# A perceiver block on one core: the Gelus of the expert stage by single PSUM banks in a ring of five, and its rounds written out

### What is the reference?

```python
xn = rms_norm(x, gamma_x)
se = rms_norm(slot_embeds, gamma_slot)
logits = jnp.einsum('bsd,etd->bset', xn, se)
dispatch = jax.nn.softmax(logits, axis=1)
slots = jnp.einsum('bsd,bset->betd', xn, dispatch)
h = jax.nn.gelu(slots @ w1, approximate=False)
processed = h @ w2
combine = jax.nn.softmax(logits.reshape(b, s, e * t), axis=-1)
out = jnp.einsum('bnd,bsn->bsd', processed.reshape(b, e * t, d), combine)
```

### What does the change do?

The Gelu is split into four, one a bank, and `hidden` writes into a ring of five banks (the four of before and bank 6). The four matmuls of a group wait together until all but the last of the group before have been through their Gelu. Bank 6 held the logits and the turned matrices; those now go through banks 4 and 5, the logits are copied once to `l_sb` by ScalarE, and the logits with slots on the rows come from four transposes of that copy in place of four matmuls. The order within a round is new on all engines, and all rounds but those of GpSimd are written out (`moe_turns`), with no loop. VectorE does the same operations in a new order; its part of the diff is left out.

```diff
-        MISC, TURN = bank[5], bank[6]
+        l_sb = sb("l_sb", [P, SLOTS])
+        MISC = bank[5]
+        RING = bank[0:4] + [bank[6]]
+
+
+        def moe_slot(g, k, b):
+
+            return BG * (NK * g + k) + b
...
         def moe_pe(pe):
             def norm_T(g):
+                at_least(pe, "m_dsub", g)
                 pe.wait_ge(s["m_xr"], g + 1)
+                pe.transpose(MISC[:, 0:P], xr[:], ident[:]).then_inc(s["m_xrT_mm"], 1)
+
+            def logits(g):
                 at_least(pe, "x_upd", 2 * G + g - 3)
-                pe.transpose(KVB[:, 0:P], xr[:], ident[:]).then_inc(s["m_xrT_mm"], 1)
-
-            def logits_T(g, par):
+                pe.wait_ge(s["m_xrT"], g + 1)
+                pe.matmul(KVB[:, :], xrT[:, g % 2], seT[:], start=True, stop=True).then_inc(s["m_lg_mm"], 1)
+
+            def logits_T(g):
                 at_least(pe, "m_dT", g)
-                pe.wait_ge(s["m_xrT"], g + 1)
+                pe.wait_ge(s["m_lg_sb"], g + 1)
                 for k in range(NK):
-                    mm = pe.matmul(MISC[:, k * P:(k + 1) * P], seT[:, k * P:(k + 1) * P], xrT[:, par], start=True, stop=True)
+                    mm = pe.transpose(MISC[:, k * P:(k + 1) * P], l_sb[:, k * P:(k + 1) * P], ident[:])
                 mm.then_inc(s["m_lgT_mm"], 1)
 
-            def logits(g, par, turned):
-                pe.wait_ge(s["m_xrT"], g + 1)
-                at_least(pe, "m_cT", g)
-                if turned:
-                    pe.wait_ge(s["m_chT"], g - 2)
-                pe.matmul(TURN[:, :], xrT[:, par], seT[:], start=True, stop=True).then_inc(s["m_lg_mm"], 1)
-
-            def x_w1(g, par):
-                pe.wait_ge(s["m_dsub"], g + 1)
-                pe.matmul(MISC[:, :], xrT[:, par], w1[:], start=True, stop=True).then_inc(s["m_xw_mm"], 1)
+            def x_w1(g):
+                pe.wait_ge(s["m_xrT"], min(g + 2, G))
+                if g + 1 == G:
+                    pe.wait_ge(s["m_dsub"], G)
+                pe.matmul(MISC[:, :], xrT[:, g % 2], w1[:], start=True, stop=True).then_inc(s["m_xw_mm"], 1)
...
-            def hidden(g, par, k):
+            def hidden(g, k):
 
                 if k == 0:
-                    for done in ("m_dT", "m_cT", "m_xw"):
-                        pe.wait_ge(s[done], g + 1)
-                at_least(pe, "m_h", NK * g + k)
+                    pe.wait_ge(s["m_dT"], g + 1)
+                    pe.wait_ge(s["m_xw"], g + 1)
+                at_least(pe, "m_h", moe_slot(g, k, BG - 1) - len(RING) + 1)
                 for b in range(BG):
                     own = slice(b * S, (b + 1) * S)
-                    mm = pe.matmul(bank[b][:, :], disp[own, par, k * P:(k + 1) * P], xw[own, par], start=True, stop=True)
-                mm.then_inc(s["m_h_mm"], 1)
-
-            def combine(g, par, k):
-                pe.wait_ge(s["m_h"], NK * g + k + 1)
+                    n = moe_slot(g, k, b)
+                    pe.matmul(RING[n % len(RING)][:, :], disp[own, g % 2, k * P:(k + 1) * P], xw[own, g % 2],
+                              start=True, stop=True).then_inc(s["m_h_mm"], 1)
+
+            def combine(g, k):
+                pe.wait_ge(s["m_h"], moe_slot(g, k + 1, 0))
                 if k == 0:
+                    pe.wait_ge(s["m_cT"], g + 1)
                     at_least(pe, "m_ch", g)
...
+            def turn_ch(g):
+                pe.wait_ge(s["m_xw"], min(g + 3, G))
+                pe.wait_ge(s["m_ch"], g + 1)
+                for j in range(KH):
+                    mm = pe.transpose(MISC[:, j * P:(j + 1) * P], ch[:, j * P:(j + 1) * P], ident[:])
+                mm.then_inc(s["m_chT_mm"], 1)
...
-            def body(g, par, near):
+            def body(g, near):
                 now, nxt, prev = near(0), near(1), near(-1)
                 if now:
-                    hidden(g, par, 0)
-                if prev:
-                    combine(g - 1, 1 - par, 3)
+                    hidden(g, 0)
                 if nxt:
-                    x_w1(g + 1, 1 - par)
+                    x_w1(g + 1)
+                if near(2):
+                    logits(g + 2)
+                if prev:
+                    turn_ch(g - 1)
+                if now:
+                    hidden(g, 1)
+                    combine(g, 0)
+                if nxt:
                     turn_comb(g + 1)
-                if prev:
-                    turn_ch(g - 1, nxt)
                 if now:
-                    hidden(g, par, 1)
-                    combine(g, par, 0)
-                if prev:
-                    project_out(g - 1)
-                if now:
-                    hidden(g, par, 2)
-                    combine(g, par, 1)
+                    hidden(g, 2)
+                    combine(g, 1)
                 if nxt:
                     turn_disp(g + 1)
+                if now:
+                    hidden(g, 3)
+                if prev:
+                    project_out(g - 1)
                 if near(2):
-                    logits(g + 2, par, prev)
+                    logits_T(g + 2)
                 if now:
-                    hidden(g, par, 3)
-                    combine(g, par, 2)
-                if near(2):
-                    logits_T(g + 2, par)
+                    combine(g, 2)
+                    combine(g, 3)
                 if near(3):
                     norm_T(g + 3)
...
-            pipeline(pe, body, 3, 1)
+            moe_turns(body)
+
+        def moe_turns(body):
+            for g in range(-4, G + 1):
+                body(g, lambda k: 0 <= g + k < G)
...
-            def exps(g):
+                nc.scalar.activation(xrT[:, g % 2], MISC[:, 0:P], ACT.Copy, bias=0.0, scale=gam_x[:, 0:1]).then_inc(s["m_xrT"], 1)
+
+            def logits_copy(g):
+                act.wait_ge(s["m_lg_mm"], g + 1)
+                at_least(act, "m_cmax", g)
+                at_least(act, "m_lgT_mm", g)
+                at_least(act, "m_c", g)
+                nc.scalar.copy(l_sb[:], KVB[:, :]).then_inc(s["m_lg_sb"], 1)
...
             def gelu(g, k):
-
-                act.wait_ge(s["m_h_mm"], NK * g + k + 1)
                 at_least(act, "m_ch_mm", NK * g + k - 1)
-                nc.scalar.activation(h_act[:, k % 2].rearrange("p b n -> p (b n)"), scores_ps[:].rearrange("p b n -> p (b n)"),
-                                     ACT.Gelu).then_inc(s["m_h"], 1)
-
-            def body(g, par, near):
+                for b in range(BG):
+                    n = moe_slot(g, k, b)
+                    act.wait_ge(s["m_h_mm"], n + 1)
+                    nc.scalar.activation(h_act[:, k % 2, b], RING[n % len(RING)][:, :], ACT.Gelu).then_inc(s["m_h"], 1)
+
+            def body(g, near):
                 if near(1):
-                    exps(g + 1)
+                    comb_exp(g + 1)
+                if near(2):
+                    norm_T(g + 2)
+                if near(1):
+                    disp_exp(g + 1)
                 if near(0):
-                    for k in range(NK):
+                    gelu(g, 0)
+                if near(2):
+                    logits_copy(g + 2)
+                if near(0):
+                    for k in range(1, NK):
                         gelu(g, k)
-                if near(3):
-                    norm_T(g + 3, 1 - par)
-
-            pipeline(act, body, 3, 1)
+
+            moe_turns(body)
...
```

More of the change, by code:

```diff
@@ L121, in perceiver @@
             f_dn_mm x_moved fw_r identb_sb m_clip se_clip c_gbs xkeep f_r f_r2
-            m_xw""".split()
+            m_xw m_lg_sb""".split()
         s = {n: sem(n) for n in names}
@@ L1018, in x_w1 @@
-            def x_w1(g, par):
-                pe.wait_ge(s["m_dsub"], g + 1)
-                pe.matmul(MISC[:, :], xrT[:, par], w1[:], start=True, stop=True).then_inc(s["m_xw_mm"], 1)
+            def x_w1(g):
[3 more added lines that the diff above has]
+                pe.matmul(MISC[:, :], xrT[:, g % 2], w1[:], start=True, stop=True).then_inc(s["m_xw_mm"], 1)
             def turn_comb(g):
+                pe.wait_ge(s["m_lg_sb"], min(g + 2, G))
@@ L1023, in turn_comb @@
                 pe.wait_ge(s["m_c"], g + 1)
                 for k in range(NK):
-                    mm = pe.transpose(TURN[:, k * P:(k + 1) * P], comb[:, k * P:(k + 1) * P], ident[:])
+                    mm = pe.transpose(KVB[:, k * P:(k + 1) * P], comb[:, k * P:(k + 1) * P], ident[:])
                 mm.then_inc(s["m_cT_mm"], 1)
[L1028 to L1034, removed]
@@ L1036, in turn_disp @@
             def turn_disp(g):
+                at_least(pe, "m_chT", g - 1)
                 pe.wait_ge(s["m_d"], g + 1)
-                pe.wait_ge(s["m_xw"], g + 1)
                 for k in range(NK):
@@ L1056, in combine @@
+            def combine(g, k):
+                pe.wait_ge(s["m_h"], moe_slot(g, k + 1, 0))
                 if k == 0:
+                    pe.wait_ge(s["m_cT"], g + 1)
                     at_least(pe, "m_ch", g)
                 for b in range(BG):
```

(151 more changed lines are left out.)

### What does the profiler show before the change?

The page is one execution under the profiler, slowest core; times in us unless marked ns, Lnnn a source line. Parts: engine busy times, 40 slices in busy tenths (PEclk is TensorE's granted clock), DMA queues, the critical chain, the costliest instruction groups (busy, mean ns, idle before and its releaser), DMA issues. The chain is left out here.

```text
span 1066.6 us, 28728 instructions
## 1 busy us (share of the span) xinstructions
PE 904.3 (85%) x8490; PEld 599.5 (56%) x8490; DVE 708.6 (66%) x2031; ACT 714.6 (67%) x1845; POOL 350.0 (33%) x814
## 2 busy tenths in 40 slices
PE   6999999997788757898988887899999999784443
PEld 5777777775677632333333332677777777452111
DVE  3777777775788555545455541577777777587886
ACT  4888888884354425767676674588888888433555
POOL 2444444443666420001010000244454544431110
PEclk9999999998899888999999999799999999755555
DMA  6111111110000000000000000111111110000000
GB/s 209 37 34 34 35 34 39 34 34 11 2 0 0 1 1 1 1 1 0 0 0 0 0 1 1 31 35 34 35 37 35 34 34 21 1 1 0 1 20 20
DMA packets 23543, 22.70 MB, mean 21 GB/s; under 512 B 2241, under 2 KB 22849, under 8 KB 23377
## 3 DMA queue, kind: packets, MB, share of 16 engines
q1 hardware_dynamic: 23504, 22.22, 6.7%
HBM read 21.16 MB, written 1.05 MB: 21 GB/s over the span
## 5 line engine op out<-in xcount | busy, mean ns | idle before, releaser
L443 ACT ACTIVATE probs<-scores_ps,neg_max 128x257 f32<-128x257 f32 x512 | 238.1, 477 | 23.3 <-DVE neg_max L519 23.2
L519 DVE TENSOR_REDUCE neg_max<-scores_ps 128x1 f32<-128x257 f32 x512 | 183.4, 416 | 27.1 <-PE scores_ps L287 24.7
L1125 ACT ACTIVATE probs<-scores_ps 128x2048 f32<-128x2048 f32 x64 | 120.2, 1878 | 80.2 <-PE scores_ps L1051 80.0
L294 PE MATMUL bank<-cols_first,probs 128*128 128x128 f32 x1024 | 143.7, 277 | 1.3 <-DVE x_all L562 0.7
L223 POOL TENSOR_SCALAR veps<-mv 128x1 f32<-128x1 f32 x96 | 21.4, 223 | 342.8 <-DVE mv L217 342.8
L294 PEld LDWEIGHTS bank<-cols_first,probs 128*128 128x128 f32 x1024 | 115.0, 141 | 20.0 <-issue 17.1
L443 ACT ACTIVATION_READ_ACCUMULATOR probs<-scores_ps,neg_max 128x1 f32 x512 | 104.9, 205 | 0.0
L287 PE MATMUL scores_ps<-kT,q_bd 32*128 32x257 f32 x1024 | 93.2, 434 | 4.6 <-ACT probs L443 4.6
L1051 PE MATMUL scores_ps<-xw,disp 32*128 32x512 f32 x512 | 78.2, 682 | 19.3 <-ACT probs L1125 19.3
L1059 PE MATMUL bank<-probs,combT 128*32 128x512 f32 x512 | 72.4, 640 | 1.0 <-ACT probs L1125 1.0
L652 POOL TENSOR_TENSOR vl_bd<-vl,last_mask 16x512 f32<-16x512 f32 x32 | 40.3, 1258 | 94.9 <-PE bank L332 94.9
(11 more groups left out here) (219 smaller groups left out, 2027.7 us busy)
## 6 DMA issues: line engine op xcount, KB each, us to landing
ctxT<-in_ctx_main SPq DMA_DIRECT2D x128, 128.0 KB, 2.0
cols_last<-in_cols_last SPq DMA_DIRECT2D x1, 1057.0 KB, 9.9
x_all<-in_x SPq DMA_DIRECT2D x1, 960.0 KB, 7.1
cols_moe<-in_cols_moe SPq DMA_DIRECT2D x1, 769.0 KB, 6.5
cols_self<-in_cols_self SPq DMA_DIRECT2D x1, 646.0 KB, 8.2
out_x<-x_all SPq DMA_DIRECT2D x1, 512.0 KB, 2.9
out_x<-x_all SPq DMA_DIRECT2D x1, 384.0 KB, 2.6
cols_first<-in_cols_first SPq DMA_DIRECT2D x1, 371.0 KB, 3.0
```

What stands on the lines that cost most here:

```text
L294: mm = pe.transpose(PTB[k][:, c * P:(c + 1) * P], probs[:, b, c, k * P:(k + 1) * P], ident[:])
L443: nc.scalar.activation(probs[:, b, c, :], bank[c][:, 0:KM + 1], ACT.Exp, bias=neg_max[:, b, c:c + 1], scale=1.0, accum_out=row_sum[:, b, c ...
L519: dve.tensor_reduce(neg_max[:, b, c:c + 1], bank[c][:, 0:KM + 1], AX.X, ALU.max, negate=True).then_inc(s["mx_sb"], 1)
L1125: nc.scalar.activation(h_act[:, k % 2].rearrange("p b n -> p (b n)"), scores_ps[:].rearrange("p b n -> p (b n)"), ACT.Gelu).then_inc(s["m_ ...
```

### How long did it take before?

| what | value |
|---|---|
| time, median of three runs | 1068.31 us (1064.76 to 1072.68) |
| profiled execution, its time | 1068.42 us |
| profiled execution, its span | 1066.6 us |
| mean granted TensorE clock | 0.899 of full speed |
| busy over the span: PE, DVE, ACT, POOL | 85%, 66%, 67%, 33% |
| 400 to 580 us (inside the expert stage): PE, DVE, ACT busy of 180 us | 155.43, 91.35, 120.64 us |
| granted clock in that stretch | 0.94 |
| first Gelu of the expert stage starts | 395.86 us |
| last Gelu of the expert stage starts | 658.20 us |

### Did it help?

New time over old: 0.9736, so faster.

The changed kernel takes 1039.98 us (median of four runs, 1038.4 to 1040.53) against 1067.05 us for the kernel before in the same comparison: a ratio of 0.9736, with a 95% interval of 0.9695 to 0.9777 (the two medians alone give 0.9746).

What follows compares the result with a forecast made beforehand. The prediction took a ring between TensorE and ScalarE to bound the expert stage. Split and ring left a round at about 16.3 us, writing out the loop gave 12 us, a longer start took back 1 to 2: 1057 us, 1045 to 1075.

Steps and rivals of the forecast that it cites:

- A ring between two engines bounds the stage: Expert stage: matmuls start only when a 1.88 us Gelu ends and take 1.14 us; ScalarE idles 1.26 us.
- the rival that the prediction named: TensorE, in order behind bank copies, misses the third Gelu's end: about 1095 us; slower by over 1% had 0.10.
- The split alone is a draw: Even expert round: four Gelus cost 0.60 us more a group, shorter gaps give it back; about 16.3 us, as before.
- the third group: Third gap of a round, 1.64 us with the logits ahead of it: claimed to lose another 0.4 us.
- work without a gap behind the fourth Gelu: End of a round on ScalarE: two table loads of 1.28 us, a copy and two exponentials, claimed without idle time.
- Every second round is long because of the loop: Expert rounds in the loop: some 1.7 us more every second round, the first 4.4; writing out should remove 12 us.
- The one round of 20.6 us that the prediction also gave to the loop: Where the loop begins: 4.91 us idle before a Gelu, the round 4.4 us longer, counted in the loop's 12 us.
- A longer start takes back 1 to 2 us: Start of the expert stage: logits, copy, transposes in a row and one round more cost 1 to 2 us.

### Why was the prediction right in direction and wrong in size?

**The main cause.** The ring's fifth bank brings most of the gain. With four banks in place of five and all else of the change kept, the kernel took 1060.66 us against 1039.98: 20.7 us. The gap in front of a group of Gelus grew by 0.49 us (0.78 to 1.27; 0.30 to 0.79 where the copy of the logits fills a part), three times in each round, and 3 x 0.49 us in 15 rounds is 22 us. The second cause is TensorE's clock. In the kernel before it fell to its lower level at the turn of nearly every second round; idle matmuls that keep TensorE busy there, put into the kernel before, brought 8.9 us (1058.45 against 1067.33). The changed kernel has the clock at 1.00 from its third round on without them, and so from 435 to 605 us have both variants of it with four banks (with the Gelu split and with one Gelu a group): it isn't the ring that holds the clock up but the rest of the change, and of that rest the written-out rounds don't do it by themselves (1068.48 us, the clock still falling).

**The sum, by steps.** From before at 1067.33 us: the new order, the copied logits and the written-out rounds with one Gelu a group give 1056.16 us (11.2 less, of which keeping the clock up is worth 8.9 by the idle matmuls, so some 2 us are left for the order); splitting the Gelu over four banks without a fifth gives 1060.66 (4.5 more); the fifth bank gives 1039.98 (20.7 less). A split without the spare bank costs time; it pays only by what the spare bank lets start sooner. The 2 us of the order are a difference of two differences, and a net figure: with one Gelu a group the changed kernel has gaps of 1.40 us where the kernel before has 1.26, some 6 us over the 15 rounds, and a start of the stage that is 3.3 us longer. So the order as such is worth more than 2 us; no run took it apart.

**"A ring between two engines bounds the stage": right.** In the kernel before the Gelu ended, the next matmuls started 0.05 us later, and ScalarE stood idle for 1.26 us. The changed kernel still waits there, 0.78 us a group; the rival that the prediction named, that TensorE would come too late and the 1.26 us stay, did not come about.

**"The split alone is a draw": wrong, and this is the step that failed in the sum.** It priced a Gelu of 512 elements at 0.62 us, the busy time of the exponential of that size, and so four at 2.48 us against 1.88, which ate all that the ring gave. The mechanism was right; the term was mis-sized. A Gelu of one bank shows 0.603 us, but in a row the starts lie 0.49 us apart and four take 2.06 us: the split costs 0.18 us a group and not 0.60. The gap shrinks by 0.48 us, one start-to-start step, and not by 0.62. With these numbers a round changes by -0.30 in two of its groups (2.06 + 0.78 against 1.88 + 1.26), -0.68 in the third, where the logits no longer stand ahead of the matmuls (3.52 became 2.84), and -0.17 from the last group to the next round (6.45 became 6.28): -1.45 us, from 16.26 to the 14.81 that the trace shows, and 22 us over 15 rounds where the prediction had none. Of the 1.45 us the split and the ring make 0.90 (0.30 in each of three groups); 0.38 in the third group, which the prediction had as 0.4, and the 0.17 are the order's, some 8 us over the 15 rounds. The prediction had no term for the 0.17: it took ScalarE to work without a gap behind the fourth Gelu, where it stood idle for 0.29 us ahead of a copy (513.24 us in the kernel before).

The Trainium skill, "ScalarE: Activation LUTs", section "What ACT_TABLE_LOAD costs", states that an activation with immediate scale and bias takes 186 ns and 0.833 ns an element, and that back-to-back activations overlap by about 93 ns. By that page a bank's Gelu would take an estimated 612 ns with starts 519 ns apart, and four an estimated 2.17 us; this trace is near it and a little below, with 603 ns, 0.49 us and 2.06 us, and the sums here go by the trace.

**"Every second round is long because of the loop": wrong cause, nearly right size.** The prediction gave 12 us to the loop because the long rounds seemed to come with its period (its own figures, five rounds at 1.7 us and one at 4.4, make 12.9). Written out and otherwise unchanged, the kernel before took 1068.48 us (ratio 1.0005), with 17.86 and 16.26 us rounds in turn as before. The long rounds are TensorE at half speed: the same eight matmuls took 2.09 us in them and 1.14 us in the others, behind two idle stretches of 1.04 and 1.03 us, with the granted clock at 0.72 from 517.5 to 521.5 us. Idle stretches as long were followed by full speed at other turns (1.03 and 1.03 us at 551.97 and 553.63), so why it was nearly every second turn stays open; that shortening them to 0.59 us brought the 8.9 us is measured. The size was read from the long rounds themselves, so it came near (12 us against 8.9) although the cause was wrong. A period of two was no sign of a loop of two, and the trace of before already spoke against it: the loop holds the third to the twelfth round, but the second and the thirteenth (from 412.10 and 602.24 us) are long too, and the ninth and tenth (from 535.44 and 551.70 us) are both short. The Trainium skill, "TensorE: Matmul & The Clock Gate", section "A second HAM failure mode: psum-queue depth-cycling", describes, of a bf16 kernel, a clock that goes back and forth between its two levels because TensorE idles shortly and often between groups of matmuls; the trace of before, in float32, agrees, with stretches at 1.00, 0.72, 0.96 and 1.00 one after another. The one round of 20.6 us that the prediction also gave to the loop (412.10 to 432.73 us) is another thing: VectorE quantizes weights for some 4 us there, and TensorE waits 4.38 us for a copy behind that. The changed kernel has the quantization too, in a first round of 17.62 us.

**"A longer start takes back 1 to 2 us": too little; it was 3.3 to 4.2 us.** From the first transpose of the stage to the first Gelu it was 17.29 us (378.57 to 395.86) and is 21.48 us (375.17 to 396.65), so 4.2 us more; the two variants of the changed kernel with four banks took 20.80 and 20.55 us. The transposes, in the kernel before and after:

```profile
378.57 0.45 PE L1002 MATMUL bank<-cols_first,xr 128*128 128x128 f32 x1 [4.17 <-DVE xr L1153]
...
375.17 0.45 PE L1009 MATMUL bank<-cols_first,xr 128*128 128x128 f32 x1 [4.05 <-DVE xr L1183]
```

The first Gelu starts only 0.8 us later because this execution of the changed kernel came to the stage 3.4 us earlier. The change leaves the stages ahead alone, and in the six profiled kernels, which are the same up to there, this transpose starts anywhere from 375.07 to 378.57 us; so that is luck of the execution.

### What carries over to other kernels?

Price a split by the distance of the starts of neighbouring instructions in the trace, not by the length of one: here a bank's Gelu was 0.60 us long and cost 0.49. Here two engines hand buffers to each other and back, and one spare buffer paid by one such step a group, while the split that makes room for it cost 4.5 us by itself; so the two are judged together. If the same matmuls take twice as long in some rounds, read the granted clock there before looking for a cause in the code.

### What did the runs show of the hardware that had not been expected?

- Work added to TensorE made the kernel faster: some 1.2 us of matmuls that nobody reads, at each turn, brought 8.9 us. With two idle stretches of 0.59 us (0.59 and 0.74 at other turns) the clock stayed at 1.00; two stretches of 1.03 to 1.19 us in the same place had been followed by half speed at some turns and not at others.
- A longer idle stretch that stood alone did not bring the clock down: in the changed kernel with four banks TensorE stood idle for 1.26 us ahead of 498.26 us, with the next such stretches 0.61 us long, and the clock from 435 to 605 us was 1.00.
- Activations on ScalarE overlap by some 0.11 us when they follow one another without a wait: 0.603 us long, starts 0.49 us apart.
- Sixteen written-out rounds ran no faster than the same rounds with ten of them in a loop of two an iteration (1068.48 against 1067.33 us).
